# A two-layer graph network on one core: setup merged into the scatter stage, three scatter tables, and the degree counted in the message stage

## The chip, the cores and the metric

The kernel runs on one core of a Trainium2 chip. The metric is the device time of one execution in microseconds.

## What is computed

3125 nodes of 256 values, 50,000 edges sorted by destination. Two layers, each followed by a layer norm of the sum with its input:

```python
def layer0(x, row, col, w, K, b):                 # row = src, col = dst
    agg = segment_sum(w[:, None] * x[col], row)
    return relu(agg @ K + b)
def layer1(h, src, dst, ea, eW1, eb1, eW2, eb2, nW1, nb1, nW2, nb2, gamma, beta):
    m = relu(concat([h[src], h[dst], ea]) @ eW1 + eb1) @ eW2 + eb2
    agg = segment_sum(m, dst)
    u = relu(concat([h, agg]) @ nW1 + nb1) @ nW2 + nb2
    return layernorm(h + u) * gamma + beta
x = layernorm(x + layer0(x, src, dst, edge_weight, K, b0))
x = layernorm(x + layer1(x, (src, dst), edge_attr, ...))
```

Since `eW2` is linear, the kernel sums relu(...) per destination first and multiplies by `eW2` after. Then `eb2` has to be added as often as a node has incoming edges: aggregate = eW2^T sum + degree x eb2. The degree (edges per destination node) is what the change counts in another way.

## The kernel before, in words

Edges come in 392 tiles of 128 (`n_tiles`), nodes in 25 blocks of 128 (`NB`, 3200 rows, `NP`). Since the edges are sorted by destination, the destinations of one to four neighbouring tiles fall in a window of 64 nodes (`W`; 132 windows, `win_tiles`: four tiles each up to tile 256, two each behind), and those of one or two tiles in a window of 32 (`SW`). The engines run separate programs that meet at semaphores; every program is a fixed order of steps, so whatever waits holds all that stands behind it on its engine. The stages are separate blocks, one after the other.

**Setup (L279 to L510).** SyncE loads constants and x transposed in 25 pieces of 128 KB (L331); TensorE multiplies them by K (L394), ACT copies (L364), GpSimd stores `xk` (L378). Four scatter tables in DRAM of 3328 rows (`TABLES`) are filled, two from ACT (L356), two from SyncE (L341), one with the bias and three with zeros, the source being one row of 256 values repeated. GpSimd sets M (128 x 19200) to zero (L373). VectorE checks that the windows hold, derives window starts and keys (L466 to L495), and then counts the degree: 28 times it writes one-hots of the low 6 bits (L501) and of the high bits (L503) of 14 tiles' destinations, of which TensorE sums the outer products (L405). The counts are turned (L409) and stored in `deg_scratch`.

**Scatter stage (`neighbour_fast`, L587 to L801).** The first layer's sum over edges. Tiles 0 to 187 (dense, windows at the low nodes) go through a matrix M of counts weighted by w: ACT makes a one-hot of the source's low bits (L680, L687), VectorE one of the key times w (L637), TensorE multiplies them (L732), VectorE adds the result into M at a place read from a register (`to_m`, L648). Two tiles share one addition up to tile 128, then each has its own. Tiles 188 to 391 (51 quads of four) are scattered: SyncE loads the source row (L591) and a 32-row window of `xk` per tile (L598), VectorE makes one-hots (L613, L615, L617) and indices (L624, L630), TensorE picks (L740) and multiplies (L751), ACT copies (L693, L701), and GpSimd adds 128 rows to a table by an indirect DMA (L797). Scatter i goes to table i mod `TABLES` and waits until the one before it on that table has landed. `indices(k)` waits until quad k-3 has landed, since there are 12 message buffers. The order is written out by steps s, four per quad: `dense_at` spreads the dense tiles over the first 4 x P1 = 144 steps, `unit_at` the 38 groups of four transposes of M and products with `xk` (L761, L656, L769, L705) over the 60 steps behind. A slower way (`neighbour_pass`) is passed over with this data.

**Node stage.** Five groups of five blocks. SyncE loads a group's rows of every table (L1144), VectorE adds the tables (L1051) and the M part (L1054), adds x (L1063), normalises (L1066 to L1082; the root is taken on GpSimd, L1028), TensorE transposes (L1096) and multiplies by the two node parts of eW1 (L1106). `sum_tables(i+1)` stands before block 3 of group i in VectorE's order.

**Message stage (`message_sum`, L1188 to L1434).** Per tile: GpSimd gathers rows of A (L1261, 24 buffers), TensorE multiplies the picks and edge attributes (L1379, four PSUM buffers, three tiles ahead), VectorE joins (L1283), ACT takes relu (L1344), TensorE sums into windows of 32 (L1390). ACT makes the picks of each 64-node window from the destination row: square (L1330), then relu(1 - square) into `lhs` (L1339), a 64 x n one-hot of the edge's destination. Per octet of tiles (four windows) TensorE turns the sums (L1398) and VectorE adds them to `sumT` at a place read from a register (L1301).

**Final stage.** Seven chunks of four blocks; TensorE works through w2, nW1, nW2 (L1482, L1497, L1507); the degree comes from DRAM, broadcast, once per chunk (L1467).

## Time and profile before

| what | us |
|---|---|
| three runs | 1424.9, 1431.2, 1433.0 (median 1431.2) |
| the profiled execution, as timed | 1437.3 |
| its span in the trace | 1435.6 |
| setup | 0 to 106.6 |
| scatter stage, first and last scatter | 122.6, 512.3 |
| node stage | 524 to 658 |
| message stage | 660 to 1243 |
| final stage | 1244 to 1433 |
| TensorE busy, mean granted clock | 1173.3 (82%), 0.90 of full |
| VectorE, ACT, GpSimd busy | 827.9, 610.8, 813.2 |

Stages follow each other, so a microsecond gained in one is gained in all, unless the next one starts its transfers later or worse. A share of the whole span says little: each stage has another engine that ends last. The timeline's rows give start and duration, engine, line, operation and in brackets the idle time before it with what ended it; "issue" is idle time in which nothing in the trace was waited for.

### The profile page before, as it was taken

How to read it: one execution, taken by the hardware profiler on the slowest of the kernel's cores; microseconds unless marked ns; L12 is line 12 of the kernel's file. 1: busy time of each engine (PE TensorE's matmuls, PEld its weight loads, DVE VectorE, ACT ScalarE, POOL GpSimd, SP SyncE). 2: the span in 40 equal slices, each digit the busy share in tenths (PEclk: the TensorE clock that was granted, in tenths of full speed). 3: DMA queues.
4: the chain of work that ended last, by engine and by line, in shares of the span. 5: the costliest groups of instructions: out<-in, count | busy, mean ns of one | idle time of the engine just before them, and what ended most of it. 6: DMA issues, size and time to landing. Idle time of an engine off the chain costs nothing. (4 is left out here: it accounts for less than half of the span.)

```text
span 1435.6 us, 20865 instructions
## 1 busy us (share of the span) xinstructions
PE 1173.3 (82%) x4757; PEld 534.2 (37%) x4757; DVE 827.9 (58%) x2329; ACT 610.8 (43%) x1354; POOL 813.2 (57%) x695
## 2 busy tenths in 40 slices
PE   5546767868798928895999999979988888699996
PEld 3443433323366613342222222222233333255554
DVE  7687767868854526544555555635555555323345
ACT  1104554544422202233666666646766776311000
POOL 6104888877887722335777777746766664023222
PEclk9756787877999968997999999989999999899998
DMA  9806888787887758887999999979899999212210
GB/s 323 274 1 125 127 127 124 117 149 118 125 126 112 102 118 273 288 279 221 304 286 273 271 272 267 284 231 268 251 272 261 267 259 239 67 58 68 72 39 31
DMA packets 171855, 268.00 MB, mean 187 GB/s; under 512 B 22844, under 2 KB 107325, under 8 KB 171724
## 3 DMA queue, kind: packets, MB, share of 16 engines
q0 software_dynamic: 62832, 136.02, 43.1%
q1 hardware_dynamic: 102060, 123.62, 30.1%
q10 hardware_dynamic: 6832, 6.95, 1.4%
q8 instruction: 42, 0.69, 0.2%
q14 instruction: 89, 0.73, 0.2%
HBM read 199.97 MB, written 66.52 MB: 186 GB/s over the span
## 5 line engine op out<-in xcount | busy, mean ns | idle before, releaser
L1261 POOL DMA_INDIRECT gat_ma<-A_scratch,sci x392 | 374.5, 955 | 178.8 <-issue 97.5
L1379 PE MATMUL ps_p_ma<-rhs_ma,lhs_ma 128*128 128x512 f32 x784 | 407.2, 629 | 55.7 <-DMA lhs_ma<-in_eaT 34.8
L797 POOL DMA_INDIRECT table_scratch<-msg_q,idx_q x204 | 318.2, 1560 | 145.8 <-ACT msg_q L701 85.0
L1344 ACT ACTIVATE gat_ma<-gat_ma 128x512 f32<-128x512 f32 x392 | 240.7, 622 | 165.3 <-DVE gat_ma L1283 165.2
L1283 DVE TENSOR_TENSOR gat_ma<-ps_p_ma,gat_ma 128x512 f32<-128x512 f32 x392 | 259.0, 680 | 10.2 <-PE ps_p_ma L1379 9.8
L1379 PEld LDWEIGHTS ps_p_ma<-rhs_ma,lhs_ma 128*128 128x128 f32 x784 | 124.2, 191 | 294.2 <-DVE gat_ma L1283 137.7
L732 PE MATMUL ps_k_d<-kr_d,lw_d 128*128 128x250 f32 (+3 forms) x376 | 160.9, 551 | 69.9 <-DVE M L648 35.5
L1301 DVE TENSOR_TENSOR sumT<-ps_t_ma,sumT 128x128 f32 x264 | 75.0, 284 | 134.9 <-PE ps_t_ma L1398 132.2
L732 PEld LDWEIGHTS ps_k_d<-kr_d,lw_d 128*128 128x128 f32 x376 | 76.8, 236 | 136.7 <-issue 90.9
L1390 PE MATMUL ps_a_ma<-gat_ma,hot_ma 128*32 128x512 f32 x784 | 104.6, 606 | 1.9 <-ACT gat_ma L1344 1.9
L680 ACT ACTIVATE sq_d<-iotaK,nlo 128x128 f32<-128x128 f32 x188 | 74.0, 394 | 57.8 <-PEq L322 57.8
L1330 ACT ACTIVATE sq_ma<-drow_ma,nwin 64x512 f32<-64x512 int32 (+1 forms) x132 | 79.7, 604 | 38.8 <-DMA drow_ma<-in_dst_row 38.6
L1277 DVE TENSOR_TENSOR hot_ma<-iota,relS 128x128 f32<-128x128 f32 x98 | 27.8, 285 | 107.1 <-PE ps_a_ma L1390 107.0
L1526 ACT ACTIVATE uT<-ps_z,nb 128x512 f32<-128x512 f32 (+1 forms) x28 | 18.0, 641 | 163.7 <-PE ps_z L1497 163.7
L769 PE MATMUL ps_g_d<-xkd,mt_d 128*128 128x256 f32 x300 | 77.9, 399 | 11.5 <-ACT aggd L705 7.4
L701 ACT COPY msg_q<-ps_m_q 128x1024 f32<-128x1024 f32 x51 | 51.7, 1013 | 83.5 <-PE ps_m_q L751 81.4
L637 DVE TENSOR_SCALAR kr_d<-iotaK,key,w_c 128x250 f32<-128x250 f32 (+3 forms) x188 | 82.5, 458 | 0.0
L1614 POOL TENSOR_TENSOR rstd<-vare,half 128x4 f32<-128x4 f32 (+1 forms) x14 | 14.5, 1034 | 115.2 <-DVE vare L1560 115.2
L1039 POOL TENSOR_TENSOR bo<-bo,eb 128x512 f32<-128x512 f32 x25 | 34.3, 1373 | 75.0 <-ACT bo L1134 75.0
L615 DVE TENSOR_SCALAR same_q<-srow_q,src_c,w_c 128x128 f32<-128x128 int32 x204 | 76.6, 376 | 0.0
L687 ACT ACTIVATE lw_d<-sq_d 128x128 f32<-128x128 f32 x188 | 56.2, 299 | 43.6 <-PE ps_k_d L732 43.5
L617 DVE SCALAR_TENSOR_TENSOR junk_q<-srow_q,src_c,tri 128x128 f32<-128x128 int32 x204 | 70.6, 346 | 0.0
(150 smaller groups left out, 1475.8 us busy)
## 6 DMA issues: line engine op xcount, KB each, us to landing
rhs_ma<-B_scratch SPq DMA_DIRECT2D x132, 128.0 KB, 6.4
srow_q<-in_src_row SPq DMA_DIRECT2D x51, 256.0 KB, 3.9
part<-table_scratch SPq DMA_DIRECT2D x20, 640.0 KB, 6.2
drow_ma<-in_dst_row SPq DMA_DIRECT2D x98, 128.0 KB
lhs_ma<-in_eaT SPq DMA_DIRECT2D x98, 128.0 KB, 6.5
table_scratch<-zero SPq DMA_DIRECT2D x2, 3328.0 KB, 19.8
win_q<-xk_scratch SPq DMA_DIRECT2D x204, 32.0 KB
A_scratch<-ao SPq DMA_DIRECT2D x25, 256.0 KB, 3.6
```

The source lines that it names most:

```text
L615: dve.tensor_scalar(same[:, r, j, :], srow[:, r, j, :], src_c[:, t:t + 1], w_c[:, t:t + 1], ALU.is_equal, ALU.mult).then_inc(q_hot, 1)
L637: dve.tensor_scalar(kr[:, t % 4, 0:n], iotaK[:, 0:n], key[:, t:t + 1], w_c[:, t:t + 1], ALU.is_equal, ALU.mult).then_inc(d_kr, 1)
L732: pe.matmul(ps_k[:, g % 2, 0:n], lw[:, t % 4, :], kr[:, t % 4, 0:n], start=t == dense_tiles[g][0], stop=t == dense_tiles[g][-1]).then_inc( ...
L769: pe.matmul(ps_g[:, 0:D], mt[:, u % 3, z * P:(z + 1) * P], xkd[:, c, :], start=c == 0, stop=c == KT - 1).then_inc(d_gm, 1)
L797: pool.indirect_dma_start(table[i % TABLES][:, :], bass.IndirectOffsetOnAxis(ap=idx[:, s:s + 1], axis=0), msg[:, s, :], None, compute_op=A ...
L1261: pool.indirect_dma_start(gat[:, t % NGAT, :], None, A_d[:, :], bass.IndirectOffsetOnAxis(ap=sci[:, t:t + 1], axis=0)).then_inc(m_gat[t % ...
L1283: dve.tensor_tensor(gat[:, t % NGAT, :], ps_p[:, t % 4, :], gat[:, t % NGAT, :], ALU.add).then_inc(m_join, 1)
L1301: dve.tensor_tensor(cols, ps_t[:, o % 2, :].rearrange("p (q n) -> p q n", n=P)[:, :, j * SW:(j + 1) * SW], cols, ALU.add).then_inc(m_add, 1)
L1330: act.activation(sq[:, b % 2, 0:n * P].rearrange("p (j e) -> p j e", e=P), drow[:, q:q + n, :], ACT.Square, bias=nwin[0:W, t:t + 1]).then_ ...
L1344: act.activation(gat[:, t % NGAT, :], gat[:, t % NGAT, :], ACT.Relu).then_inc(m_relu, 1)
L1379: pe.matmul(ps_p[:, t % 4, :], lhs[:, t % (4 * NQ), :], rhs[:, b % 4, :], start=True, stop=True).then_inc(m_prod, 1)
L1390: pe.matmul(ps_a[j * SW:(j + 1) * SW, o % 2, :], hot[:, t % (4 * NQ), :], gat[:, t % NGAT, :], start=r == 0, stop=r == len(sum_tiles[4 * o ...
```

## The change

- Setup and scatter stage become one block. VectorE sets M's first 5 and next 8 block rows to zero, ACT copies zeros to the last 12. The tables are filled by three DMAs on ACT's queue, each from 3328 zero columns of M in two pieces per partition. x comes in five pieces of 640 columns; `xk` is kept in `aggd` and stored in five DMAs. The dense tiles start at step 8 and end at 4 x 33 = 132 (P1). `xkd` is loaded after quad 1. The turned copies go from VectorE to ACT, the block sums from ACT to VectorE, which now adds the bias there.
- The one-hots of a quad are made by three wide operations (compare, compare, multiply by w) and no longer by one plus four.
- TABLES is 3; the slower way uses two tables.
- The degree is no longer counted in the setup. In the message stage ACT's second activation also writes its sum over the tiles (`accum_out`), so column b of `cnt` (64 partitions) holds how many edges of window b go to each of its 64 nodes. For five batches of windows VectorE scales and turns 32x32 squares (`fix`), SyncE stores them and loads them broadcast to 128 partitions (1 MB), and VectorE adds each window's 64 counts to `deg` (128 x 3200) at a place read from a register (`degree`): two windows per step, from 12 tiles behind the first tile of the batch's last window. The last batch comes after all sums. The final stage reads `deg` from SBUF.
- The final stage's constants are allocated later; their loads are unchanged.

```diff
-TABLES = 4
+TABLES = 3
-    P1 = 36
+    P1 = 33
+    DSTART = 8
...
+                        for r in range(TABLES):
+                            act.dma_start(table[r].rearrange("(p a n) c -> p a (n c)", p=P, a=FILL),
+                                          zeros[:, None, :].broadcast_to([P, FILL, FW])).then_inc(s_tables[r], 16)
+                        for b in range(NB):
+                            act.wait_ge(s_xmm, b + 1)
+                            act.copy(aggd[:, x_order[b // BPI] * BPI + b % BPI, :], ps_m[:, b % 4, 0:D]).then_inc(s_xcp, 1)
+                            if b % 2 and ZV + b // 2 < NB:
+                                act.copy(M[:, ZV + b // 2, :], M[:, 0, :]).then_inc(s_m, 1)
...
+                        rows(0)
+                        rows(1)
+                        sp.wait_ge(m_tab0, 3)
+                        for g in range(NI):
+                            sp.wait_ge(s_xst[g], 16)
...
-                            dve.tensor_scalar(same[:, r, j, :], srow[:, r, j, :], src_c[:, t:t + 1], w_c[:, t:t + 1],
-                                              ALU.is_equal, ALU.mult).then_inc(q_hot, 1)
+                                dve.tensor_tensor(same[:, r, :, :], srow[:, r, :, :],
+                                                  src_c[:, t:t + 4][:, :, None].broadcast_to([P, 4, P]), ALU.is_equal)
+                                dve.wait_ge(q_one, k + 1)
+                                dve.tensor_tensor(hot[:, r, :, :], one[:, r, :, :],
+                                                  w_c[:, t:t + 4][:, :, None].broadcast_to([P, 4, SW]), ALU.mult).then_inc(q_hot, 1)
...
+                            else:
+                                dve.wait_ge(s_m, NB - ZV)
+                                for r in range(TABLES):
+                                    dve.wait_ge(s_tables[r], 16)
...
-                    for b in range(n_tiles // DB):
-                        if b >= 2:
-                            dve.wait_ge(s_cnt, b - 1)
-                        cols = slice(b * DB, (b + 1) * DB)
-                        dve.tensor_tensor(lohot[:, b % 2, :, :], iotab[:, None, 0:W].broadcast_to([P, DB, W]),
-                                          lo[:, cols][:, :, None].broadcast_to([P, DB, W]), ALU.is_equal)
-                        dve.tensor_tensor(hihot[:, b % 2, :, :], iotab[:, None, 0:NK].broadcast_to([P, DB, NK]),
-                                          hi[:, cols][:, :, None].broadcast_to([P, DB, NK]), ALU.is_equal).then_inc(s_digit, 1)
...
+        batches = [(0, 32), (32, 64), (64, 96), (96, 120), (120, NBW)]
+        for m, (b0, b1) in enumerate(batches):
+            first = win_tiles[b1 - 1][0]
+            fix_at.setdefault(first - 3, []).append(m)
+            cst_at.setdefault(min((first + 16) // 4, QT), []).append(m)
+            cld_at.setdefault(min((first + 16) // 4 + 1, QT), []).append(m)
+            for b in range(b0, b1):
+                deg_at.setdefault(min(first + 12 + (b - b0) // 2, n_tiles), []).append(b)
...
+                            sp.dma_start(cntb[:, m % 2, :, :], cnt_d[m * SW:(m + 1) * SW, :].rearrange("b p -> (b p)")[None, :]
+                                         .rearrange("o (b p) -> o b p", p=W).broadcast_to([P, SW, W])).then_inc(m_cld[m % 2], 16)
...
+                        dve.memset(cnt[:, :], 0.0).then_inc(m_cnt, 1)
                         if first_pass:
+                            dve.memset(deg[:, :], 0.0)
                             dve.memset(sumT[:, :, :], 0.0).then_inc(m_tab, 1)
...
+                        def degree(b):
+                            m = batch_of[b]
+                            i = b - batches[m][0]
+                            at = dve.value_load(mbase_i[0:1, win_tiles[b][0]:win_tiles[b][0] + 1], min_val=0, max_val=NP - W)
+                            if i == 0:
+                                dve.wait_ge(m_cld[m % 2], 16 * (m // 2) + 16)
+                            if b:
+                                dve.wait_ge(m_deg, b)
+                            cols = deg[:, bass.ds(at, W)]
+                            dve.tensor_tensor(cols, cntb[:, m % 2, i, :], cols, ALU.add).then_inc(m_deg, 1)
...
-                                           ACT.Relu, bias=1.0, scale=-1.0).then_inc(m_pick, n)
+                                           ACT.Relu, bias=1.0, scale=-1.0,
+                                           accum_out=cnt[:, slot[b]:slot[b] + 1]).then_inc(m_pick, n)
...
-                        sp.dma_start(deg[:, i, 0:n * P], deg_d[:, rows].broadcast_to([P, n * P])).then_inc(f_h[i], 16)
```

## Rows read from the trace of the kernel before

**Rows 1.** The page's part 4, the chain that ended last, by engine.
```profile
PE 12%; DVE 1%; issue 0%; POOL 0%; DVEq 0%; POOLq 0%
```
**Rows 2.** Windows of the setup: length, busy by engine, clock, DMA share, GB/s.
```profile
0.00:66.00 66.00, 36.73 (x201) 28.14 (x202) 43.74 (x83) 10.49 (x26) 30.75 (x33) 0.86 0.98 323
20.00:40.00 20.00, 15.81 (x58) 11.68 (x57) 6.68 (x29) 5.21 (x14) 7.02 (x13) 0.91 0.99 337
```
**Rows 3.** Groups by line, 0 to 120 us: busy us, mean ns, idle before.
```profile
L501 DVE TENSOR_TENSOR lohot<-iotab,lo 128x896 bf16<-128x896 bf16 x28 | 30.3, 1082 | 0.0
L394 PE MATMUL ps_x<-kw,xt 128*128 128x256 f32 x100 | 29.4, 453 | 17.4 <-DMA xt<-in_xT 11.5 <-ACT xo L364 5.9
...
L503 DVE TENSOR_TENSOR hihot<-iotab,hi 128x700 bf16<-128x700 bf16 x28 | 24.6, 879 | 0.0
...
L373 POOL MEMSET M<- 128x19200 f32 x1 | 16.1, 16092 | 0.0
```
**Rows 4.** Timeline: window loads, first and last scatter.
```profile
108.66 3.64 SPq L598 DMA_DIRECT2D win_q<-xk_scratch  x4
...
122.59 1.69 POOL L797 DMA_INDIRECT table_scratch<-msg_q,idx_q  x1 [72.79 <-ACT msg_q L701]
...
512.31 1.54 POOL L797 DMA_INDIRECT table_scratch<-msg_q,idx_q  x1 [0.30 <-issue]
```
**Rows 5.** Waits, 122 to 516 us, GpSimd: us in total, times, longest.
```profile
POOL table_scratch L797 <- ACT msg_q L701: 85.0, 11, 72.8
...
POOL table_scratch L797 <- DMA table_scratch<-msg_q,idx_q: 3.5, 5, 1.6
```
**Rows 6.** The page's part 5, costliest groups.
```profile
L701 ACT COPY msg_q<-ps_m_q 128x1024 f32<-128x1024 f32 x51 | 51.7, 1013 | 83.5 <-PE ps_m_q L751 81.4
...
L615 DVE TENSOR_SCALAR same_q<-srow_q,src_c,w_c 128x128 f32<-128x128 int32 x204 | 76.6, 376 | 0.0
```
**Rows 7.** Timelines of GpSimd and VectorE: quads' last scatters, and indices waiting for their landing.
```profile
135.75 1.54 POOL L797 DMA_INDIRECT table_scratch<-msg_q,idx_q  x1 [0.30 <-issue]
139.93 0.16 DVE L630 TENSOR_TENSOR idx_q<-jump_q,src_c 128x4 int32<-128x4 f32 x1 [0.57 <-DMA table_scratch<-msg_q,idx_q]
...
270.09 1.54 POOL L797 DMA_INDIRECT table_scratch<-msg_q,idx_q  x1 [0.30 <-issue]
276.51 0.16 DVE L630 TENSOR_TENSOR idx_q<-jump_q,src_c 128x4 int32<-128x4 f32 x1 [3.62 <-DMA table_scratch<-msg_q,idx_q]
```
**Rows 8.** Timeline of VectorE: an addition into M straight behind another.
```profile
355.42 0.50 DVE L648 TENSOR_TENSOR M<-ps_k_d,M 128x325 f32 x1 [0.20 <-DVE M L648]
```
**Rows 9.** Timeline of VectorE and TensorE, node stage, third group.
```profile
595.43 2.12 DVE L1051 TENSOR_TENSOR acc<-part,acc 128x1280 f32<-128x1280 f32 x1 [0.35 <-DMA part<-table_scratch]
600.53 0.44 PE L1096 MATMUL ps_th<-ident,h 128*128 128x128 f32 x2 [2.68 <-DVE h L1082]
```
**Rows 10.** Timeline of VectorE, message stage: its start, and one octet.
```profile
662.76 10.72 DVE L1267 MEMSET sumT<- 128x12800 f32 x1 [21.72 <-issue]
...
806.14 0.29 DVE L1277 TENSOR_TENSOR hot_ma<-iota,relS 128x128 f32<-128x128 f32 x1 [3.23 <-PE ps_a_ma L1390]
...
809.10 0.29 DVE L1301 TENSOR_TENSOR sumT<-ps_t_ma,sumT 128x128 f32 x1 [1.46 <-PE ps_t_ma L1398]
...
816.99 0.29 DVE L1277 TENSOR_TENSOR hot_ma<-iota,relS 128x128 f32<-128x128 f32 x1 [3.23 <-PE ps_a_ma L1390]
```
**Rows 11.** Windows of the message stage: PE, PEld, DVE, ACT, POOL, clock, DMA.
```profile
700.00:740.00 40.00, 38.67 (x133) 11.38 (x135) 23.25 (x53) 27.59 (x49) 30.55 (x32) 1.00 1.04 295
940.00:980.00 40.00, 30.84 (x96) 9.10 (x98) 17.01 (x39) 20.80 (x37) 20.69 (x22) 0.87 0.78 221
```
**Rows 12.** Timeline of VectorE, the message stage's last additions.
```profile
1241.72 0.29 DVE L1301 TENSOR_TENSOR sumT<-ps_t_ma,sumT 128x128 f32 x1 [0.27 <-DVE sumT L1301]
1242.62 0.29 DVE L1301 TENSOR_TENSOR sumT<-ps_t_ma,sumT 128x128 f32 x1 [0.61 <-DVE sumT L1301]
```
**Rows 13.** DMA issues by line: KB each, median us to landing.
```profile
nw<-in_nW SPq DMA_DIRECT2D x1, 1024.0 KB, 8.9
```

More of the change, by code:

```diff
@@ L39 @@
 GPI = TPI // 2
-TABLES = 4
+TABLES = 3
+GT = 2
 D = 256
@@ L547, in build, with window_tables, step @@
         q_add = sems("q_add", 12)
+        def window_tables(dve, s_tab, more):
+            seq = [0]
+            def step(ins):
+                seq[0] += 1
+                ins.then_inc(s_tab, 1)
+                dve.wait_ge(s_tab, seq[0])
+            step(dve.tensor_scalar(base[:, :], base[:, :], float(W), None, ALU.add))
+            step(dve.tensor_copy(base_i[:, :], base[:, :]))
+            more(step)
+            return seq[0]
         NQD = (n_tiles - ND) // 4
@@ L606, in _, with step @@
                     def _(dve):
+                        done = [0]
+                        def step(ins):
+                            done[0] += 1
+                            ins.then_inc(s_const, 1)
+                            dve.wait_ge(s_const, done[0])
+                        dve.memset(M[:, 0:ZF, :], 0.0).then_inc(s_zero, 1)
+                        dve.memset(ones[:, :], 1.0)
+                        dve.memset(wide[:, 0:1], 10.0)
+                        dve.wait_ge(s_iota, 2)
+                        dve.tensor_copy(iota[:, :], it_i[:, 0:W])
@@ new lines, in _ @@
+                        step(dve.tensor_tensor(reach[:, 2:3], reach[:, 0:1], wide[:, 5:6], ALU.subtract))
+                        dve.wait_ge(s_chk, 16)
+                        dve.tensor_reduce(mn[:, :], chk[:, :, :], AX.X, ALU.min)
+                        dve.tensor_copy(wfirst[0:QA, :], chk[0:QA, 0:1, 0].broadcast_to([QA, 4]))
+                        dve.tensor_copy(wfirst[QA:QT, :].rearrange("p (g j) -> p g j", j=2),
+                                        chk[QA:QT, 0:4:2, 0:1].broadcast_to([QT - QA, 2, 2]))
@@ new lines, in _ @@
+                        dve.tensor_reduce(bad[:, :], odd[:, :, :].rearrange("p a b -> p (a b)"), AX.X, ALU.add).then_inc(s_bad, 1)
+                        dve.wait_ge(s_dst, 16)
+                        dve.tensor_copy(dst_c[:, :], dci[:, :]).then_inc(s_bad, 1)
+                        dve.memset(base[:, :], -float(W))
+                        dve.wait_ge(s_src, 16)
+                        dve.tensor_copy(src_c[:, :], sci[:, :])
+                        step(dve.tensor_scalar(src_i[:, :], sci[:, 0:ND], 7, None, ALU.arith_shift_right))
@@ new lines, in _ @@
+                        step(dve.tensor_scalar(first_b[:, :], first_b[:, :], float(NP - W), None, ALU.min))
+                        message_tables(dve, m_tab0, True)
+                        dve.tensor_scalar(relP[:, :], relS[:, ND:n_tiles], far[:, :], None, ALU.add)
+                        step(dve.tensor_tensor(relD[:, DP:ND], dst_c[:, DP:ND], mbase[:, DP:ND], ALU.subtract))
+                        for a0, a1, wd in widths:
+                            rel = relS if a1 <= DP else relD
+                            ins = dve.scalar_tensor_tensor(key[:, a0:a1], src_h[:, a0:a1], float(wd), rel[:, a0:a1], ALU.mult, ALU.add)
@@ L607, in onehots @@
+                        step(ins)
+                        step(dve.tensor_scalar(key[:, :], key[:, :], far[:, :], None, ALU.add))
+                        dve.memset(M[:, ZF:ZV, :], 0.0)
+                        dve.wait_ge(s_w, 16)
                         def onehots(k, j):
-                            r, t = k % 2, ND + 4 * k + j
+                            r, t = k % 2, ND + 4 * k
                             if j == 0:
@@ L1313, in _ @@
                                 add(k)
+                            for m in fix_at.get(s, []):
+                                fix(m)
+                            for b in deg_at.get(s, []):
+                                degree(b)
                         for s in sorted(add_at):
@@ L1319, in _ @@
                                     add(k)
+                        for b in deg_at.get(n_tiles, []):
+                            degree(b)
                     @block.scalar
```

480 lines of the change are left out of this document (212 added, 268 removed).

## The prediction

> **What bounds the kernel now.** I read the chain of waits first. It ends in the last stage, and TensorE's products hold 12 of its 13% of the span [rows 1]. The change leaves that stage's order alone and only takes its `deg` transfers away, so nothing is expected there. A chain that ends so late says nothing about the earlier stages, so I took them one by one from the timeline; they follow each other strictly.
>
> *Setup, 0 to 106.6 us.* Two bounds follow each other. Up to 66 us the 16 DMA engines are full: a share of 0.98 at 323 GB/s [rows 2]. From 52.6 us on VectorE works alone on the degree's one-hots: 28 x 1082 ns + 28 x 879 ns = 54.9 us of busy time [rows 3]. Before that it lost some 16 us to casts that lay beside GpSimd's 16.1 us memset of M [rows 3], which the DMA time covers.
>
> *Scatter stage, 106.6 to 514 us.* The first scatter starts at 122.59 us, the last at 512.31 [rows 4]. GpSimd's issue is the bound: a gap of 0.3 us and an instruction of 1.54 us give 1.847 us each [rows 4], x 204 = 377 us of the 391 that the stage takes; waits for `msg_q` behind the first one are 85.0 - 72.8 = 12.2 us, waits for an older scatter 3.5 us [rows 5].
>
> *Node stage, 524 to 658 us*: bound by TensorE with a hole per group of five blocks. *Message stage, 660 to 1243 us*: TensorE is 38.67 of 40 us busy at full clock [rows 11].
>
> **The change part by part.** The sum is made against the profiled execution (span 1435.6 us, 1437.3 us as timed); the median of three runs is 1431.2, so it is 6 us on the slow side and I carry only the difference over.
>
> **1. Setup: -58 us.** The degree's 54.9 us, its transposes and the block boundary go. What then sets the first scatter is the DMA time, since each window row of `xk` has to be stored first and all three fills are waited for. The bytes now: 66 us x 323 GB/s = 21.3 MB [rows 2]. One fill of 3328 KB goes; `x`, `xk` and the constants stay: 17.9 MB. At 337 GB/s, the stretch from 20 to 40 us [rows 2], that is 53 us, from about 1 us: 54.5. Behind it come four window loads of 0.91 us each (3.64 us for four [rows 4]), their landing, four products, the 1.0 us copy to `msg_q` [rows 6]: I take 9.5 us, less than the 13.9 from 108.66 to 122.59 because the products there also stood behind the first dense tiles, which now start at step 8. First scatter at 64, so 122.6 - 64 = 58 us gained. VectorE's own chain is covered: the casts no longer meet a GpSimd memset, the table chain ended at 52.6 with 20 us of waiting in it, and the two new memsets of M (3840 and 6144 columns, at sumT's 10.72 us for 12800 [rows 10]: 3.2 and 5.1 us) fit well before 54. ACT's twelve copies of 768 columns and 25 copies of `xk` (under 1.0 us each by the 1024-column copy [rows 6]) come to some 20 us and are covered too. Bounds: at most 64 us gained if the larger pieces run at the best stretch, at least 45 if the `x` chain starves (rival 3).
>
> A rule bears on this. In the row the small `x` loads and the large fills share the engines. The Trainium skill ("DMA: Bandwidth & Descriptors", Queues, rings and completion order) says that each DMA engine goes round-robin between its queues and changes only at packet boundaries. By it the 13 KB pieces would take most of every turn, and `x` and `xk` would come after the fills; that the time stays the same if the engines stay full is my own reading. Rival 3 is that case.
>
> **2. Scatter with three tables instead of four: +10 us.** A scatter now waits for the one three before it, 3 x 1.847 = 5.54 us, not 7.39. The latency can be read where VectorE's `idx_q` waits for a landing: the scatter of 135.75 is answered at 139.93, 4.2 us, the one of 270.09 at 276.51, 6.4 us [rows 7]. These are the first and the last of 17 such pairs; the middle one is about 4.9 us, and four are above 5.3. Excess over the window is some 0.1 us per scatter, x 204 = 20, halved because neighbours are late together: 10 (0 to 30).
>
> **3. Denser dense part, cheaper one-hots: +3 us.** 188 dense tiles go into 124 steps instead of 144, 6.07 per quad instead of 5.22. On VectorE a quad saves about 1.06 - 0.6 - 0.2 us (four 128x128 compares of 376 ns, started 0.26 us apart [rows 6], against one wide one and a product by w; the wide one at 512 columns I take at 0.6). Where each tile has its own addition into M, quads took up to 8.1 us against GpSimd's 7.39; at 16% more tiles I expect about 1 us more on ten quads. The turns spread over 72 steps instead of 60 and half of VectorE's copies go to ACT, which should give back part of the waits before `msg_q` late in the stage. Together +3 (-6 to +12).
>
> **4. Node stage: -12 us.** One table less is one load of 640 KB and one addition of 1.49 us per group. In the third group the last table's addition begins at 595.43, and TensorE starts again at 600.53 after 2.68 us idle [rows 9]. Without the last table the chain is 2.7 us shorter. Three such holes, and part of the half-clock matmuls behind each: 3 x 3.4; the first group 1.9. 12 (8 to 16).
>
> **5. Message stage, start: +3 us.** `deg` is 3200 columns of memset ahead of sumT's on VectorE: 3200 x 10.72 / 12800 = 2.7 us [rows 10], and the 160 columns of `cnt`. The first join waits for it and TensorE does not catch up. 3 (1 to 3).
>
> **6. Degree additions: +16 us.** 132 windows, each a value load, a wait for the one before and a 128x64 addition, two per step for 12 to 16 steps: about seven and a half octets of tiles carry 120 of them. The nearest row is the addition into M, which has the same load and wait: at 355.42, 0.20 us of gap behind an operation of 0.5 us [rows 8]. With a 0.2 us operation I take 0.55 us from one to the next and 0.7 us more per step. VectorE idles 3.23 + 1.46 us per octet of 10.85 (806.14 to 816.99 [rows 10]), but at the two points where TensorE is doing sums; in between joins and products run at the same pace, with four PSUM slots. Of 5.6 us added per octet about 2.1 pass through: 7.5 x 2.1 = 16 (3 to 40). The accumulator reads on ACT (132, at most 0.3 us) are hidden: ACT is 27.6 of 40 us busy [rows 11].
>
> **7. Tail: +9 us.** The last batch's count is added after all sums. A dependent addition takes 0.29 + 0.27 us there, one with a value load 0.29 + 0.61 [rows 12]; twelve at 0.75 = 9 (5 to 11). The store and load before it start at step 387, near 1233 us, and should be in by 1241.
>
> **8. Count loads: +3 us.** Five broadcast loads of 1 MB. A load of 1024 KB takes 8.9 us to land [rows 13], and the 2.6 MB of weights cost 8 us of TensorE (30.84 busy instead of 38.67 [rows 11]). A single megabyte should be absorbed by prefetch: 3 (0 to 15).
>
> Sum: -58 + 10 + 3 - 12 + 3 + 16 + 9 + 3 = -26. 1435.6 - 26 = 1410 of span; 1431 - 26 = 1405.
>
> **The rivals.**
> 1. *The additions hide.* VectorE's idle 4.7 us per octet takes them, tables cost nothing: 1405 - 16 - 6 = 1383.
> 2. *The degree on the critical path (slower).* Every addition stands between two joins. It decides above (26 + 16 + 7)/120 = 0.41 us of path each; at the tail's 0.9 us, 120 x 0.9 - 16 = 92 more: 1497 at worst, 1450 at 0.5. For it: a value load can't run ahead of a wait. Against it: the M row [rows 8]. Its place is the four bursts, and nothing else has to go wrong.
> 3. *x starves.* x and xk come behind the fills: 10.2 MB at 337 GB/s = 30 us, then 29.4 us of x products [rows 3], from 6 us; with 9.5 us of windows and 2 for the last store the first scatter comes at 77: 13 us later, 1418.
> 4. *Three tables too few.* At 6 us mean latency the pace is 2.0 us: 204 x 0.153 = 31 instead of 10: 1426.
> 5. *It doesn't do what it says*: the degree's 54.9 us lies on the timeline alone, so removing it must show; no chance of its own.
>
> **How the numbers follow.** Forecast 0.54, rival 1 0.20, rival 2 0.06, rival 3 0.11, rival 4 0.09. Range 1378 to 1430: it holds all but rival 2 and the far side of rival 1. A measurement of this kernel can't tell less than 0.5% (7 us) from no change. Faster 0.84, same 0.10 (the edges of rivals 3 and 4 and of item 6), slower 0.06.
>
> **What would show it.** First scatter at 64 us; scatter waits for older scatters of 10 us rather than 3.5; no hole of 2.7 us at the node stage's fourth block; VectorE's joins stretched in four bursts near tiles 136, 264, 330 and 380; twelve small additions after the last sumT one. The forecast is wrong if the first scatter comes after 80 us, if the stretches of the bursts are over 3 us longer per octet, or if the message stage as a whole is not 25 to 40 us longer.

## The result and the profile after

The changed kernel takes **1455.82 us** (median of 4 runs, 1451.86 to 1457.92) against 1432.12 us for the kernel before on the same chip. The ratio is 1.0165, 95% interval [1.0115, 1.0216]: slower by 1.65%, where 1405 us and a gain were forecast. The profiled execution took 1456.41 us, with a span of 1454.6.

The stages are told apart by six marks in the timelines: the start of the first and of the last scatter, the memset of `half` with which the node stage begins, SyncE's first message weight load, VectorE's first join (`gat_ma<-ps_p_ma`), and TensorE's first product of the last stage (`ps_f`). Worked out from them, in us:

```
                      before    after   changed   forecast
to the first scatter   122.6     65.3    -57.3    -58
first to last scatter  389.7    401.1    +11.4    +10 and +3
node stage             135.9    122.0    -13.9    -12
start of messages       14.0     17.5     +3.5    +3
first join to ps_f     573.7    649.1    +75.4    +16, +9 and +3
```

Everything up to the message stage came as predicted. That stage grew by 75 us where 28 were expected; with its start it is 78.9 us longer, and the prediction had named less than 25 or more than 40 as a sign that it is wrong.

The windows of the setup (length, busy time of each engine, clock, DMA share, GB/s):

```profile
0.00:20.00 20.00, 8.98 (x22) 6.58 (x23) 16.39 (x66) 3.28 (x6) 0.74 (x6) 1.00 0.87 343
20.00:40.00 20.00, 8.50 (x33) 6.62 (x32) 4.78 (x1) 5.46 (x12) 1.94 (x2) 0.83 1.00 421
40.00:60.00 20.00, 12.01 (x61) 9.77 (x59) 4.93 (x26) 10.19 (x23) 2.62 (x3) 0.92 0.51 166
```

With the DMA engines full, 421 GB/s now move where 337 did [rows 2]. The Trainium skill ("Perfetto Trace Analysis", Roofline) says that on trn2 a single active core can pass its share of 358 GB/s and is bounded by its 16 DMA engines at about 435; by that rule the trace agrees. From 40 us on they are half idle, so the DMA engines don't bound the setup to its end. GpSimd's stores of `xk` and the first scatter, from its timeline:

```profile
21.54 1.05 POOL L733 DMA_DIRECT2D xk_scratch<-aggd  x1 [20.17 <-ACT aggd L590]
29.67 0.90 POOL L733 DMA_DIRECT2D xk_scratch<-aggd  x1 [7.08 <-ACT aggd L590]
43.60 0.88 POOL L733 DMA_DIRECT2D xk_scratch<-aggd  x1 [13.04 <-ACT aggd L590]
47.77 0.87 POOL L733 DMA_DIRECT2D xk_scratch<-aggd  x1 [3.30 <-ACT aggd L590]
52.66 0.87 POOL L733 DMA_DIRECT2D xk_scratch<-aggd  x1 [4.01 <-ACT aggd L590]
65.28 1.74 POOL L744 DMA_INDIRECT table_scratch<-msg_q,idx_q  x1 [11.75 <-ACT msg_q L618]
```

The last store is issued at 52.66 us, SyncE's first window load starts at 57.56, and the first scatter comes 12.6 us behind the store. The waits of GpSimd from 65 to 470 us (us in total, times, longest) answer to [rows 5]:

```profile
POOL table_scratch L744 <- issue: 53.4, 173, 0.6
POOL table_scratch L744 <- ACT msg_q L618: 28.4, 12, 11.8
POOL table_scratch L744 <- DMA table_scratch<-msg_q,idx_q: 12.3, 19, 3.2
```

Waits for an older scatter went from 3.5 to 12.3 us, and those for `msg_q` behind the first from 12.2 to 28.4 - 11.8 = 16.6.

Now the message stage. VectorE's timeline at the head of the second burst of degree additions:

```profile
1011.98 0.23 DVE L1320 TENSOR_TENSOR deg<-cntb_ma,deg 128x64 f32 x1 [11.40 <-DMA cntb_ma<-cnt_scratch]
1012.74 0.23 DVE L1320 TENSOR_TENSOR deg<-cntb_ma,deg 128x64 f32 x1 [0.53 <-DVE deg L1320]
1012.88 0.68 DVE L1280 TENSOR_TENSOR gat_ma<-ps_p_ma,gat_ma 128x512 f32<-128x512 f32 x1
1013.49 0.28 DVE L1298 TENSOR_TENSOR sumT<-ps_t_ma,sumT 128x128 f32 x1
1013.88 0.23 DVE L1320 TENSOR_TENSOR deg<-cntb_ma,deg 128x64 f32 x1
1014.63 0.23 DVE L1320 TENSOR_TENSOR deg<-cntb_ma,deg 128x64 f32 x1 [0.52 <-DVE deg L1320]
1014.77 0.68 DVE L1280 TENSOR_TENSOR gat_ma<-ps_p_ma,gat_ma 128x512 f32<-128x512 f32 x1
```

Two things are to be seen. The first addition waits 11.40 us for the broadcast load of the counts, with all joins queued behind it in VectorE's order. And from one addition to the next it is 0.75 us, for 0.23 us of work: the rest is the value load between them. The waits of VectorE from 640 to 1240 us:

```profile
DVE sumT L1298 <- PE ps_t_ma L1424: 96.2, 63, 3.5
DVE hot_ma L1274 <- PE ps_a_ma L1416: 95.7, 30, 6.0
DVE deg L1320 <- DVE deg L1320: 31.2, 58, 0.9
DVE deg L1320 <- DMA cntb_ma<-cnt_scratch: 26.1, 4, 11.4
DVE deg L1320 <- issue: 12.9, 27, 0.8
```

The last three are new: 70.2 us in which VectorE stood before an addition. The windows of a stretch without additions and of two bursts:

```profile
700.00:740.00 40.00, 38.98 (x139) 11.69 (x138) 21.27 (x48) 27.34 (x55) 28.14 (x30) 1.00 1.05 266
805.00:840.00 35.00, 24.15 (x61) 7.06 (x62) 18.68 (x57) 15.08 (x29) 12.64 (x14) 0.85 0.59 178
1012.00:1047.00 35.00, 24.53 (x69) 7.73 (x70) 20.17 (x64) 16.74 (x40) 11.42 (x12) 0.85 0.51 155
```

TensorE falls from 97% busy at full clock to 69 and 70%, and the granted clock to 0.85. Finer windows at the head of the second burst show where the clock goes:

```profile
1001.00:1006.00 5.00, 1.69 (x10) 0.30 (x2) 0.00 (x0) 0.37 (x2) 3.78 (x5) 0.96 1.05 272
1006.00:1011.00 5.00, 0.00 (x0) 0.00 (x0) 0.00 (x0) 0.00 (x0) 2.14 (x3) 0.50 1.02 355
1016.00:1021.00 5.00, 3.76 (x7) 1.19 (x5) 2.25 (x8) 1.54 (x5) 0.00 (x0) 0.50 0.08 28
1026.00:1031.00 5.00, 3.67 (x14) 1.00 (x14) 3.09 (x10) 2.65 (x7) 2.02 (x3) 1.00 0.68 197
```

While VectorE stands for the load, TensorE runs dry (1.69 of 5 us busy, then nothing) and its clock falls to 0.50, the lower of its two levels (1.2 instead of 2.4 GHz). From 1026 us it has full clock again, although the additions go on. VectorE itself is only 53 and 58% busy in the two bursts. It is the bound through its waits, not through its work; that is why a busy share doesn't show it.

The twelve additions of the last batch stand alone at the end, against [rows 12] (two of them):

```profile
1254.47 0.23 DVE L1320 TENSOR_TENSOR deg<-cntb_ma,deg 128x64 f32 x1 [0.53 <-DVE deg L1320]
...
1262.36 0.23 DVE L1320 TENSOR_TENSOR deg<-cntb_ma,deg 128x64 f32 x1 [0.52 <-DVE deg L1320]
```

### The profile page after: what moved, and what is told of

It reads as the page before. It is cut to its first block and busy times, and to the rows that moved or that the text cites. A ratio compares the mean times of both kernels' runs of the same rounds, so it can differ in the third digit from the quotient of the medians.

```text
span 1454.6 us, 20492 instructions
## 1 busy us (share of the span) xinstructions
PE 1155.8 (79%) x4364; PEld 512.6 (35%) x4364; DVE 775.1 (53%) x2293; ACT 647.1 (44%) x1511; POOL 789.4 (54%) x673
## 5 line engine op out<-in xcount | busy, mean ns | idle before, releaser
L1405 PE MATMUL ps_p_ma<-rhs_ma,lhs_ma 128*128 128x512 f32 x784 | 422.2, 646 | 101.3 <-DVE gat_ma L1280 76.8
L744 POOL DMA_INDIRECT table_scratch<-msg_q,idx_q x204 | 320.3, 1570 | 94.0 <-issue 53.4
L670 PE MATMUL ps_k_d<-kr_d,lw_d 128*128 128x250 f32 (+3 forms) x376 | 150.0, 526 | 66.5 <-DVE M L553 34.5
L1416 PE MATMUL ps_a_ma<-gat_ma,hot_ma 128*32 128x512 f32 x784 | 108.4, 626 | 1.9 <-ACT gat_ma L1370 1.9
L711 PE MATMUL ps_g_d<-xkd,mt_d 128*128 128x256 f32 x300 | 82.2, 413 | 19.1 <-DVE aggd L562 10.6
L618 ACT COPY msg_q<-ps_m_q 128x1024 f32<-128x1024 f32 x51 | 51.6, 1012 | 65.1 <-PE ps_m_q L691 62.6
L1320 DVE TENSOR_TENSOR deg<-cntb_ma,deg 128x64 f32 x132 | 30.0, 227 | 81.0 <-DVE deg L1320 38.4
L711 PEld LDWEIGHTS ps_g_d<-xkd,mt_d 128*128 128x128 f32 x300 | 55.7, 199 | 41.6 <-ACT mt_d L625 17.8
```

Source lines behind the costliest of these rows:

```text
L670: pe.matmul(ps_k[:, g % 2, 0:n], lw[:, t % 4, :], kr[:, t % 4, 0:n], start=t == dense_tiles[g][0], stop=t == dense_tiles[g][-1]).then_inc( ...
L711: pe.matmul(ps_g[:, 0:D], mt[:, u % 3, z * P:(z + 1) * P], xkd[:, c, :], start=c == 0, stop=c == KT - 1).then_inc(d_gm, 1)
L744: pool.indirect_dma_start(table[i % TABLES][:, :], bass.IndirectOffsetOnAxis(ap=idx[:, s:s + 1], axis=0), msg[:, s, :], None, compute_op=A ...
L1405: pe.matmul(ps_p[:, t % 4, :], lhs[:, t % (4 * NQ), :], rhs[:, b % 4, :], start=True, stop=True).then_inc(m_prod, 1)
L1416: pe.matmul(ps_a[j * SW:(j + 1) * SW, o % 2, :], hot[:, t % (4 * NQ), :], gat[:, t % NGAT, :], start=r == 0, stop=r == len(sum_tiles[4 * o ...
```

## Experiments

Unless said otherwise an experiment edits the changed kernel. The kernels of one set (e1 to e4, e5 to e8, e9 to e12) ran on one chip with the kernel before beside them: its median was 1430.82 us for the first set, 1432.26 for the second and 1432.31 for the third, close enough to the 1432.12 beside the changed kernel that times are compared directly, to within the few us by which each varies. Where a stage or the last stretch, first join to `ps_f`, is given, it is read from the profile of one execution. How much such a stage varies can be seen where nothing was changed in it (the changed kernel, e1 to e4, e7 to e9 and e11): the first scatter comes at 63.7 to 67.0 us, and the scatters take 399.3 to 407.7 us.

**e1: no additions.**

```diff
-                            for b in deg_at.get(s, []):
-                                degree(b)
...
-                            if m >= 2:
-                                sp.wait_ge(m_deg, batches[m - 2][1])
```

> The changed kernel without the 132 degree additions of the message stage (the degree stays zero in the output); the counts are still made, turned, stored and loaded. Theory A, the additions on VectorE (0.755 us each, two per step, and the wait of the first of each batch for its load) take the time of the four bursts and of the tail: bursts 12.8 + 13.9 + 12.4 + 9.6 = 48.7 us, part of the 26.1 us of waits for the load, tail 10 us: 1456 - 75 = about 1381 us (1372 to 1392). Theory B, the five loads of 1 MB and the accumulator reads crowd the stage: they stay here, so only the tail and some of the waits go: above 1420 us.

Measured: 1393.53 us (1384.11 to 1398.63), ratio to before 0.9724 [0.9677, 0.9771]; last stretch 586.2 us. The 132 additions cost 62 us (75 were expected), more than twice the 28 of items 6 to 8. The loads of theory B stay in this kernel, so they are not the main cost.

**e2: no degree counting at all.** As e1, and also without the accumulators of the picks, the turning of the counts, their stores and their loads:

```diff
-                                           ACT.Relu, bias=1.0, scale=-1.0,
-                                           accum_out=cnt[:, slot[b]:slot[b] + 1]).then_inc(m_pick, n)
+                                           ACT.Relu, bias=1.0, scale=-1.0).then_inc(m_pick, n)
```

> As e1, and also without the accumulator output on ACT, the scaling, the turning, the stores and the five 1 MB loads (the degree stays zero). Theory A: within 6 us of e1, since prefetch and ACT's idle time cover them. Theory B: 20 us or more below e1.

Measured: 1383.03 us (1379.06 to 1386.77), ratio 0.9663 [0.9633, 0.9694]; last stretch 570.8 us, that of before (573.7). So items 1 to 5 alone are worth 1383.0 - 1430.8 = -48 us; the prediction had -54. By these medians the accumulators and the counts' way cost 10.5 us, between the two theories (15.4 in the last stretch of the profiles). The four runs of e1 lie 14 us apart and the two intervals touch, so this figure is weak; e11 below bears on it.

**e3: the same additions at places known in advance**, so that no value is loaded (the places are the wrong ones; the number, size and order of the additions are kept):

```diff
-                            at = dve.value_load(mbase_i[0:1, win_tiles[b][0]:win_tiles[b][0] + 1], min_val=0, max_val=NP - W)
+                            at = 23 * b
...
-                            cols = deg[:, bass.ds(at, W)]
+                            cols = deg[:, at:at + W]
```

> All degree work stays, but window b is added at the fixed column 23 b instead of at a place loaded into a register, so the 132 value loads go (the degrees land on wrong nodes). If the value load is what makes an addition 0.755 us apart, it falls to some 0.27 us apart and the bursts shrink to a third: 1456 - 35 - 6 = 1415 us (1400 to 1425); the waits for the load stay or grow. If the wait for the addition before is what costs, it stays above 0.6 us apart and the time above 1440 us.

Measured: 1409.60 us (1408.90 to 1410.52), ratio 0.9861 [0.9833, 0.9888]. The value loads alone make 46 of the 62 us. VectorE's timeline, and its waits for the load from 640 to 1240 us:

```profile
804.59 0.48 DVE L1320 TENSOR_TENSOR deg<-cntb_ma,deg 128x64 f32<-128x64 f32 x2
804.98 0.68 DVE L1280 TENSOR_TENSOR gat_ma<-ps_p_ma,gat_ma 128x512 f32<-128x512 f32 x1
```
```profile
DVE deg L1320 <- DMA cntb_ma<-cnt_scratch: 26.8, 4, 13.3
```

Two additions that depend on each other now take 0.48 us together with no gap before the join. The waits for the load are as long as before, and yet the kernel is only 16 us above e1: at least 11 of the 26.8 us are caught up. The time lies in the range expected for the value load as the cause; the wait for the addition before is still in this kernel, and it costs no gap.

**e4: spread.** The batches begin later (20 steps behind the last window's first tile, 12 for the last two), one addition at a time:

```diff
-                deg_at.setdefault(min(first + 12 + (b - b0) // 2, n_tiles), []).append(b)
+                gap, per = DEG_PACE[m]
+                deg_at.setdefault(min(first + gap + per * (b - b0), n_tiles), []).append(b)
...
+        DEG_PACE = [(20, 3), (20, 2), (20, 1), (12, 1), (12, 1)]
```

> Same work, other places: one addition every third step for batch 0, every second for batch 1, every step for batches 2 and 3, the first three batches starting 20 instead of 12 tiles behind their last window. Theory A: an addition of 0.75 us per third or second step fits into VectorE's idle time (4.7 us per octet), one per step (6 us per octet) costs about 3 us per octet: batches 0 and 1 give back 27 us and the waits of three batches (22 us) go, batch 2 gives back 8; the tail is 22 additions instead of 12: +7. 1456 - 45 = 1411 us (1400 to 1425). Theory B: no change, 1450 to 1460 us.

Measured: 1433.14 us (1424.61 to 1436.14), ratio 1.0008 [0.9983, 1.0033]; last stretch 619.1 us. VectorE's waits, 640 to 1240 us:

```profile
DVE deg L1322 <- issue: 32.6, 78, 0.8
DVE deg L1322 <- DVE deg L1322: 11.5, 21, 0.9
DVE deg L1322 <- DMA cntb_ma<-cnt_scratch: 3.3, 1, 3.3
```

Spreading takes 23 of the 62 us back, half of the 45 expected. The edit changes two more things. The waits for the load shrink from 26.1 to 3.3 us, and 22 additions instead of 12 now stand behind the last sum: from the start of the last addition into `sumT` to `ps_f` it is 21.9 us instead of 13.9, and up to that addition the stretch is 38 us shorter. What stays between the joins is the value load, which stops VectorE for 0.4 us on average (32.6 / 78) even alone.

**e5: four tables.** `TABLES = 4`, nothing else.

> The changed kernel with four tables for the scattered rows instead of three, all else kept. Theory (my items 2 and 4): one more fill of 3.4 MB in the setup, at the 421 GB/s of the fills some 8 us more before the first scatter; the scatter stage loses its waits for a scatter still under way (12.3 us of GpSimd in the changed kernel against 3.5 before), so some 8 to 10 us shorter; the node stage some 12 to 14 us longer. In all 10 us slower than the changed kernel, about 1466 us. Rival (my rival 4, three tables starve the scatters so much that it decides): the scatter stage gains 20 us or more and the whole is at or below 1450 us.

Measured: 1479.54 us (1477.49 to 1481.57), ratio 1.0327 [1.0287, 1.0367]. First scatter at 70.6 us (5.3 later), scatters 406.5 us (5.4 longer, not shorter), node stage 136.9 us (14.9 longer). GpSimd's waits from 70 to 480 us:

```profile
POOL table_scratch L744 <- ACT msg_q L618: 38.2, 12, 11.6
POOL table_scratch L744 <- DMA table_scratch<-msg_q,idx_q: 3.2, 4, 2.3
```

The fourth table does take the waits for older scatters away, 12.3 to 3.2 us, but the wait for `msg_q` grows by as much (16.6 to 26.6 behind the first): the messages come no sooner. The 5.4 us are within the spread of the stage, so what is shown is that a fourth table gains nothing there; leaving it out saves 15 us in the node stage. The whole is 24 us slower where 10 were expected.

The first scatter is another matter. The fourth store of `xk` comes at 53.27 us instead of 47.77, and the DMA engines are 76% busy from 40 to 60 us instead of 51%. So the bytes of the fills still push `x`, the stores and the first scatter back, by 5.3 us for one fill.

**e6: small pieces.** `FILL = 26`: the fills in 1 KB pieces.

> The changed kernel with the table fills cut into 26 pieces of 1 KB for each partition instead of 2 of 13 KB. Theory: the pieces are why the fills moved 421 GB/s in the changed kernel and 337 GB/s before, and the setup waits for them; 10.2 MB at 337 instead of 421 GB/s is some 6 us more before the first scatter, about 1462 us in all. Rival (the setup waits for the key and message tables on VectorE, or the fills run as fast in 1 KB pieces when nothing else is on the queues): first scatter within 2 us of the 65.3 us, time unchanged at 1456 us.

Measured: 1460.55 us (1454.78 to 1462.58), ratio 1.0186 [1.0142, 1.0230]. The same windows of the setup:

```profile
20.00:40.00 20.00, 11.28 (x38) 9.16 (x39) 4.78 (x1) 9.56 (x20) 1.94 (x2) 0.74 1.05 367
40.00:60.00 20.00, 11.05 (x56) 8.59 (x54) 4.93 (x26) 9.18 (x22) 2.62 (x3) 0.90 0.68 246
```

With the small pieces the engines move 367 GB/s against 421, but the first scatter comes at 65.85 us, 0.6 later, and the time itself is within the spread of the runs. The rival's number holds: the engines have spare time after 40 us either way. Its reason isn't separated from another: the stores of `xk` now come at 29.2, 35.3, 42.4, 47.0 and 53.4 us, the first one 8 us later and the third 1 us sooner, so the pieces change the order in which `x` arrives as well as the rate.

**e7: the additions on GpSimd.** `degree` moves to GpSimd's stream, behind the gathers:

```diff
+                        pool.wait_ge(m_tab, 1 if first_pass else MT)
                         for t in range(n_tiles):
...
+                            for b in deg_at.get(t, []):
+                                degree(b)
+                        for b in deg_at.get(n_tiles, []):
+                            degree(b)
...
-                deg_at.setdefault(min(first + 12 + (b - b0) // 2, n_tiles), []).append(b)
+                deg_at.setdefault(min(first + 44 + DEG_STRIDE[m] * (b - b0), n_tiles), []).append(b)
...
+        DEG_STRIDE = [3, 2, 1, 1, 1]
```

> The changed kernel with the 132 degree additions on GpSimd in place of VectorE, one after every third gather (every second, every one in the later batches), and the last ones after the last gather. GpSimd is 70 per cent busy in the message stage, with 131 us of waits for a free buffer; VectorE's own path keeps nothing of the additions. Theory (the cost is time on VectorE's own path between joins, and any engine with a slack of 130 us can take it): message stage of some 586 to 595 us as without the additions plus the tail, about 1400 us. Rival (the gathers are then late, since one addition with its value load takes GpSimd 1.0 us or more, 132 us in all against 131 us of slack, or VectorE loses as much on the shared port): 1430 to 1460 us.

Measured: 1403.99 us (1397.79 to 1407.14), ratio 0.9798 [0.9750, 0.9846], faster than both kernels. GpSimd's timeline and the window of the first burst's place:

```profile
897.74 0.95 POOL L1269 DMA_INDIRECT gat_ma<-A_scratch,sci  x1 [0.30 <-issue]
898.71 0.33 POOL L1263 TENSOR_TENSOR deg<-cntb_ma,deg 128x64 f32 x1
899.19 0.96 POOL L1269 DMA_INDIRECT gat_ma<-A_scratch,sci  x1 [0.16 <-issue]
```
```profile
805.00:840.00 35.00, 33.99 (x117) 10.45 (x116) 19.47 (x46) 24.92 (x50) 26.11 (x29) 1.00 1.04 296
```

An addition with its value load puts 0.2 us between two gathers that are else 1.25 apart (899.19 - 897.74 = 1.45): it starts as the gather ends, with no gap for its load. The edit also spreads the additions and starts them later; on VectorE that alone (e4) gave back 23 us, here 52 are gone.

**e8: places first.** The values of a step's two additions (four in the tail) are loaded ahead of both:

```diff
-                            for b in deg_at.get(s, []):
-                                degree(b)
+                            bs = deg_at.get(s, [])
+                            for b in bs:
+                                places(b)
+                            for b in bs:
+                                degree(b)
```

> The changed kernel with the places of the two additions of a step (four at a time in the tail) loaded one behind the other ahead of the additions, all else kept. Theory A (a value load costs the time until its value is back, and loads behind each other overlap): one wait of 0.5 us for two additions in place of two, 66 times 0.5 us or 25 to 33 us less of bursts and tail, about 1425 us. Theory B (each load stops VectorE's instruction stream for its own 0.35 to 0.5 us): unchanged, 1450 to 1456 us.

Measured: 1473.11 us (1468.89 to 1476.52), ratio 1.0295 [1.0250, 1.0340]: neither theory, 17 us slower than the changed kernel. From VectorE's timeline, a burst and the tail:

```profile
816.07 0.59 DVE L1325 TENSOR_TENSOR deg<-cntb_ma,deg 128x64 f32 x2 [1.09 <-issue]
...
1268.84 1.30 DVE L1325 TENSOR_TENSOR deg<-cntb_ma,deg 128x64 f32 x4 [2.73 <-issue]
```

Two loads leave 1.09 us of gap, four leave 2.73: the loads don't overlap each other, and each takes some 0.5 to 0.7 us. In the changed kernel the first load of a step can pass under the work ahead (at 1013.88 above the addition has no gap before it); here both lie bare.

**e9: later start.** `first + 12` becomes `first + 20`.

> The changed kernel with each batch of additions begun 8 steps later (20 behind the first tile of its last window instead of 12), all else kept, two to a step as before. Its additions with a place at the end go from 12 to more. Theory A (the 26.1 us that VectorE stands for the 1 MB load of the counts are a part of the loss of their own): those waits go from 26 to under 5 us and the time falls by some 15 to 22 us, the tail giving a few back; about 1436 us. Theory B (the load's waits only shift: the bursts behind them catch up with slack that the stall built, and the value loads are the whole loss): less than 6 us, 1450 us or more.

Measured: 1447.95 us (1444.53 to 1452.87), ratio 1.0110 [1.0070, 1.0150]. The waits for the count load are gone from VectorE, 26.1 us of them, and the time falls by 7.9: between the theories. But the tail has grown: 24 additions instead of 12 stand behind the last sum, and from the start of the last addition into `sumT` to `ps_f` it is 23.9 us instead of 13.9. Up to that addition the stretch is 20.4 us shorter. The 12 additions that left it account for about 5 of this at 0.44 us each (below), so the waits for the load cost some 15 of their 26.1 us, an estimate; the rest had been caught up. Their low clock goes in part with them: 0.90 and 0.95 in the same two bursts instead of 0.85 (815 to 850 and 1012 to 1047 us). What ended the idle time before the additions, over the whole profile (us, times); no row of the load is left:

```profile
DVE deg L1320: 42.1, 77
issue: 13.7, 29
```

**e10: the dense part's old pace.** `P1 = 36`, `DSTART = 0`.

> The changed kernel with the dense part at its old pace and start (P1 36, DSTART 0 instead of 33 and 8), all else kept. With four tables the scatter stage was not shorter (406.5 against 401.1 us), so the 11.4 us that the stage grew by are not the third table's. Theory (the denser dense steps delay the messages that ScalarE hands over, ACT waits 28.4 us in the changed kernel against 12.2 behind the first scatter before): scatter stage of 390 to 394 us, the whole some 8 to 11 us faster, about 1446 us. Rival (the turning moved to ScalarE or the picks in one instruction for each group of four are the reason, the pace is not): scatter stage and time within 3 us of the changed kernel.

Measured: 1453.12 us (1446.75 to 1459.35), ratio 1.0148 [1.0103, 1.0194]; scatters 398.6 us. That is 2.5 us less scatter stage and 2.7 us less in all, smaller than the spread of the runs, as the rival had it. GpSimd's waits for `msg_q` do fall, from 16.6 to 9.2 us. The pace may cost a few us; it doesn't explain the 11.4.

**e11: e7 without its early wait.** The wait for the zeroed sums moves into `degree`:

```diff
-                        pool.wait_ge(m_tab, 1 if first_pass else MT)
                         for t in range(n_tiles):
...
+                            if b == 0:
+                                pool.wait_ge(m_tab, 1 if first_pass else MT)
```

> The kernel with the additions on GpSimd, with its wait for the zeroed sums moved from ahead of the first gather to ahead of the first addition. Theory: the gathers start some 19 us earlier, as in the changed kernel, the first join comes 17.5 us behind the start of the stage instead of 20.9, and the whole is 3 us faster than the 1404.0 us of e7, about 1401 us. Rival (the first joins are bound by the sums' zeroing on VectorE in either case, and the gathers by the 1.25 us of each): no difference, 1404 us.

Measured: **1386.41 us** (1381.86 to 1389.87), ratio 0.9678 [0.9640, 0.9717]: 3.2% faster than the kernel before, and the fastest full version here. Against e7 it gains 17.6 us where 3 were expected. The profiled executions are 15.8 us apart. Of these 3.4 lie between SyncE's first message load and the first join, as expected, and 6.0 in the last stretch (587.4 to 581.4); 7 lie in stages that the edit doesn't touch, and vary between profiles. So only the 3.4 can be put down to the edit. From GpSimd's waits, 640 to 1200 us:

```profile
POOL gat_ma L1270 <- PE ps_a_ma L1419: 58.6, 65, 6.6
POOL deg L1265 <- POOL deg L1265: 13.7, 37, 0.7
POOL deg L1265 <- DMA cntb_ma<-cnt_scratch: 8.6, 1, 8.6
```

Without additions (e1) GpSimd waits 91.6 us for free gather buffers in the same window; 58.6 are left, so the slack held the additions. The value loads still leave 0.35 to 0.38 us between two additions there. The last addition ends 4.0 us behind the last one into `sumT` (1190.1 against 1186.1 us), where the changed kernel had 9.4. With all its additions e11 is 7 us below e1, which has none, and 3.4 above e2 (10.6 in the last stretch), which counts nothing. So the additions cost nothing on GpSimd that these runs can tell.

**e12: e11 with the old pace.**

> The kernel of e11 with the old pace and start of the dense part (P1 36, DSTART 0) as well. Theory (the two gains add): 8 to 11 us under e11, about 1391 us. Rival: as for e10, no difference to e11.

Measured: 1390.58 us (1379.85 to 1393.78), ratio 0.9703 [0.9658, 0.9747]: no gain over e11. The scatters take 394.5 us, less than in any kernel with the new pace, and the time doesn't show it. That 1391 us was met is luck: it was worked out from a forecast for e11 that was too high.

## Why the prediction was wrong

- **Item 1 (setup) was right in size, in part by luck.** 57.3 us came of 58. The engines moved more per us than taken, and were half idle after 40 us. The transfers were not done at 54.5, as the sum had it: the window loads start at 57.56, 3 us later, and the rest takes 7.7 us instead of 9.5. What sets the first scatter is the chain of `x`, its products and the `xk` stores, which runs beside the fills and is held up by them: one more fill costs it 5.3 us (e5). Rival 3 (`x` starves) is this effect at full size; it came only in small, with stores 8 and 14 us apart while the fills run and 4 to 5 behind them.
- **Items 2 and 3 (scatter).** The sum of +13 fits the +11.4 measured, but its split isn't borne out. The waits for older scatters grew to 12.3 us, near the 10 given as a sign; but item 2's 10 us were worked out as if every late scatter moved the end, and in e5 such a wait only gives way to one for `msg_q`. Item 3's pace gives 2.5 us (e10), less than the runs can tell. What makes up the rest is open: the turns moved to ScalarE, the wider one-hots and the later weight product were not tried one by one.
- **Items 4 and 5 were right**, 13.9 us for 12 and 3.5 for 3; e5 puts the fourth table's share of the node stage at 14.9 us.
- **Item 6 failed, and it is what turned the result.** It was priced at 0.55 us from one addition to the next by the addition into M [rows 8]. That operation lasts 0.50 us, so the value load for it could pass under the operation ahead; a 0.23 us addition hides hardly anything, and the distance is 0.755 us. The 0.7 us more per step has no row behind it, and two additions at 0.55 would already be more; a step measures 1.0 us where its first load passes under the work ahead (from 1013.77, where `sumT` is done, to the join at 1014.77), so 8 us are added per octet and not 5.6. Worse was the step after: about 2.1 of the 5.6 us were let onto the path. The prediction saw that VectorE's 4.7 idle us per octet [rows 10] lie at two points, while the additions stand at every step, and still let most of the work hide; no row gives the 2.1. e1 and e3 give 62 us for all additions, 46 of them value loads. Without the tail's 9.4 that is 53 us on seven and a half octets, 7.1 each; without the waits for the load as well (some 15 us, item 8) 5 each, an estimate.
- **The accumulators were put at nothing**, as hidden on ScalarE, and the way of the counts at 3 us (item 8). By e1 against e2 the two cost 10.5 us, by e11 against e2 no more than 3.4. The runs leave open which is nearer.
- **Item 7 (tail)** was 9 us; from the end of the last addition into `sumT` at 1253.2 to 1262.6 it is 9.4.
- **Item 8 (count loads)** asked only whether the megabytes would slow the gathers. It missed the wait: each batch's first addition waits for the load with all joins behind it, 26.1 us on VectorE in four waits, and TensorE falls to its lower clock meanwhile. From e9 that cost some 15 us, an estimate, where 3 were given.
- **Rival 2 happened**, at its place and in the main by its mechanism: the additions of the bursts cost (1455.8 - 1393.5 - 9.4) / 120 = 0.44 us each, above its point of decision of 0.41. The waits for the load, which it doesn't name, are in this price; without them it is about 0.32, below that point (an estimate). It was given 0.06 on the strength of the M row, although [rows 12] already showed 0.61 us of gap before a small addition with a value load, and item 7 priced its additions by that row. Item 6 should have used it too; slower would then have had a much larger chance.

In short, the step that failed is item 6: the price of an addition with its value load, and how much of it would hide in VectorE's idle time. It was to be 16 us with 9 for the tail and 3 for the loads, and was 62. Rival 1 (the additions hide) is refuted on VectorE and holds on GpSimd, as far as these runs can tell (e11 against e1 and e2).

## What to carry to other kernels

A small operation at a place read from memory is priced by its value load (here 0.5 us), not by its own time, and the gap before an operation long enough to hide the load is the wrong row to take. Slack of an engine that another one waits for at every step can't be added up over an octet: what counts is whether the work fits between two hand-overs. Look for an engine with a deep buffer behind it, like GpSimd here with 24 gather buffers; work that costs 62 us on the one costs nothing that can be told on the other. And when an experiment moves work, look where it went: e4 and e9 gain less in time than in the stretch they aim at, since they lengthen the tail.

## What the runs showed of the hardware

- Value loads on VectorE don't overlap each other: one leaves 0.53 us of gap behind a 0.23 us addition, two 1.09, four 2.73 (e8). On GpSimd it is 0.35 to 0.38 us behind an addition of 0.32, and no gap behind a gather of 0.95 (e7).
- GpSimd's additions read and write SBUF beside VectorE's joins, and the joins lost nothing that shows: they take 0.68 us in e7 as in the changed kernel, and TensorE is 97% busy from 805 to 840 us, where the first burst was. The Trainium skill ("SBUF — State Buffer", Who interferes with whom) says that a VectorE operation with two SBUF inputs contends with a GpSimd operation that reads SBUF. The joins take one input from PSUM. The one-hots `hot_ma` have both in SBUF: their median is 0.28 us in e7, in e11 and in e1, the longest 0.49, 0.37 and 0.35. No run here put two such operations against each other on purpose, so the rule stays untested.
- TensorE's granted clock fell from 0.96 to 0.50 while it was 34% busy (1001 to 1006 us) and then idle (1006 to 1011). It was back at 1.00 from 1026 us on, behind a stretch that was 96% busy (1021 to 1026; changed kernel, second burst).
- With the fills in 13 KB pieces all transfers together moved 421 GB/s over 20 us with full engines; in 1 KB pieces the same stretch had 367 GB/s (e6).
- The accumulators of the picks appear as an operation of their own on ScalarE, 0.19 us each:

```profile
700.90 0.61 ACT L1364 ACTIVATE lhs_ma<-sq_ma 64x512 f32<-64x512 f32 x1
701.42 0.19 ACT L1364 ACTIVATION_READ_ACCUMULATOR lhs_ma<-sq_ma 64x1 f32 x1
```

What all 132 and the counts' way cost together isn't settled: 10.5 us by e1 against e2, and no more than 3.4 by e11 against e2.
